# Issuing the value weights of self-attention from ScalarE's queue in a decoder layer on 8 cores

## The edit

One load is issued from another queue. SyncE still waits for the key weights (`wk_in`), and then goes straight to the context and the stream. ScalarE waits for the key weights too, after it has brought its table of functions, and issues the value weights itself; then it goes on with the queries' copy.

```diff
@@ block.sync
             query_weights(1, 1)
             sp.wait_ge(wk_in, 16)
-            sp.dma_start(wkv[:, :, KD:2 * KD], sa_wkv[:, :, KD:2 * KD]).then_inc(wv_in, 16)
             sp.dma_start(cx_raw[:], context).then_inc(cx_in, 16)
             for n in range(NW):
                 if n >= RAWS:
@@ block.scalar
             act.dma_start(consts[:], table).then_inc(consts_in, 16)
             act.wait_ge(made, 13)
             bring_table(ACT.Exp)
+            act.wait_ge(wk_in, 16)
+            act.dma_start(wkv[:, :, KD:2 * KD], sa_wkv[:, :, KD:2 * KD]).then_inc(wv_in, 16)
             queries_scaled(0)
             keys_in_blocks()
             exponentials(0)
```

## The computation

```python
x = layernorm(x + self_attention(x, Wq, Wk, Wv, Wo))            # 32 heads of 16, 8 key/value heads, rotary, causal
x = layernorm(x + cross_attention(x, context, Wq, Wk, Wv, Wo))  # 32 heads of 128, 4 key/value heads, 256 keys
x = layernorm(x + x @ base_w.T + base_b + 2 * lora(x))          # 8 experts of rank 16, the best 2 of each token

# in self_attention
q, k, v = x @ Wq, x @ Wk, x @ Wv      # Wq 512 x 512, Wk and Wv 512 x 128
q, k = rope(q), rope(k)
attn = softmax(causal(q @ k.T / 4))
return (attn @ v) @ Wo
```

## Where the time went without the edit

| what | value |
|---|---|
| time, median of 3 (lowest to highest) | 135.75 us (135.29 to 136.28) |
| profiled execution, its own time | 135.79 us |
| its span, slowest core (core 7) | 134.0 us |
| spans of the eight cores | 132.6 to 134.0 us |
| PE busy | 126.5 us, 94% |
| POOL busy | 105.6 us, 79% |
| ACT busy | 95.6 us, 71% |
| DVE busy | 86.1 us, 64% |
| granted clock of PE, by core | 0.990 to 0.999 |
| landing of a `wkv` load (two, 256 KB each), median | 5.9 us |

### Its profile

One profiled execution on the slowest core, in us unless ns is written; L12 is line 12 of the kernel. 1 busy time (PEld: TensorE's weight loads), 2 busy tenths in 40 slices (PEclk: granted clock), 3 DMA queues, 4 the chain that ended last, 5 costly groups with the idle time before them and its releaser, 6 DMA issues.

```text
span 134.0 us, 2514 instructions; the slowest of 8 cores (132.6 to 134.0 us)
## 1 busy us (share of the span) xinstructions
PE 126.5 (94%) x845; PEld 103.4 (77%) x845; DVE 86.1 (64%) x205; ACT 95.6 (71%) x236; POOL 105.6 (79%) x109
## 2 busy tenths in 40 slices
PE   7789999999999999999999999999999999999950
PEld 2377777657888889898899899888999889875740
DVE  0044889648222468787867677787897878727852
ACT  3003989967898899998887986999987544424472
POOL 7000699999999999999999999999999999930000
PEclk9999999999999999999999999999999999999999
DMA  4857999999885485486576386576475000000002
GB/s 120 181 175 228 269 295 219 348 315 328 362 301 183 157 298 186 157 281 191 154 286 201 135 298 186 164 284 198 142 288 169 0 0 0 0 0 5 0 0 78
DMA packets 5682, 24.06 MB, mean 180 GB/s; under 512 B 675, under 2 KB 1955, under 8 KB 3366
## 3 DMA queue, kind: packets, MB, share of 16 engines
q1 hardware_dynamic: 5382, 23.75, 55.4%
q10 hardware_dynamic: 288, 0.15, 0.4%
HBM read 23.64 MB, written 0.26 MB: 178 GB/s over the span
## 4 chain that ended last, share of the span: by engine, by line
PE 85%; DMA 9%; DVE 2%; SPq 1%; issue 1%; ACT 0%; DVEq 0%
PE bank L405 58%; PE bank L396 12%; DMA wkv<-in_wkv 9%; PE bank L540 3%; PE bank L505 3%; PE bank L774 3%; PE bank L483 2%; PE bank L420 1%; PE bank L444 1%; PE bank L760 1%; PE bank L764 1%; PE bank L472 1%; PE bank L778 1%; SPq L294 1%; ACT pt L791 0%
## 5 line engine op out<-in xcount | busy, mean ns | idle before, releaser
L367 POOL TENSOR_TENSOR wl<-raw,wh 128x512 fp32r<-128x512 f32 x72 | 90.2, 1290 | 0.5
L791 ACT ACTIVATE wh<-raw 128x512 fp32r<-128x512 f32 x66 | 36.7, 635 | 1.8 <-DMA raw<-in_stream 1.2
L791 ACT ACTIVATE xpth<-bank 128x512 fp32r<-128x512 f32 x16 | 9.6, 602 | 11.6 <-PE bank L396 11.6
L405 PE MATMUL bank<-wh,xtl 128*128 128x512 f32 x40 | 17.0, 426 | 0.0
L405 PE MATMUL bank<-wh,xth 128*128 128x512 f32 x40 | 15.8, 394 | 0.0
L405 PE MATMUL bank<-wl,xth 128*128 128x512 f32 x40 | 15.7, 393 | 0.0
L883 ACT ACTIVATE bank<-bank,xmax 128x256 f32<-128x256 f32 x32 | 14.4, 453 | 0.0
L1146 DVE TENSOR_SCALAR xp<-bank,xsum 128x256 f32<-128x256 f32 x32 | 14.0, 480 | 0.6
L1006 DVE TENSOR_TENSOR xptl<-bank,xpth 128x512 fp32r<-128x512 f32 x16 | 11.0, 688 | 3.7 <-ACT xpth L791 3.7
L1137 DVE TENSOR_REDUCE xmax<-bank 128x2 f32<-128x512 f32 x16 | 11.0, 686 | 3.7 <-PE bank L405 3.7
L405 PE MATMUL bank<-wl,xoh 128*128 128x512 f32 x32 | 13.0, 405 | 0.0
(11 more groups left out here) (156 smaller groups left out, 286.0 us busy)
## 6 DMA issues: line engine op xcount, KB each, us to landing
raw<-in_stream SPq DMA_DIRECT2D x17, 1024.0 KB, 5.5
raw<-in_stream SPq DMA_DIRECT2D x4, 512.0 KB, 10.3
wq<-in_wq SPq DMA_DIRECT2D x4, 256.0 KB, 3.8
wo<-in_wo SPq DMA_DIRECT2D x1, 1024.0 KB, 10.6
raw<-in_lora SPq DMA_DIRECT2D x1, 528.0 KB, 3.6
wkv<-in_wkv SPq DMA_DIRECT2D x2, 256.0 KB, 5.9
xt<-in_xt SPq DMA_DIRECT2D x1, 256.0 KB, 2.9
cx_raw<-in_context SPq DMA_DIRECT2D x1, 256.0 KB, 5.8
```

Source lines behind the costliest of these rows:

```text
L367: pool.tensor_tensor(piece(wl, n, j), piece(raw, n, j), piece(wh, n, j).bitcast(F32), ALU.subtract).then_inc(w_split, 1)
L405: mm = pe.matmul(o, l, r, start=(first and i == 0), stop=(last and i == len(ops) - 1), skip_group_check=True)
L791: return act.activation(o, i, ACT.Copy, scale=scale)
```

## Measured

The kernel now needs 6.8% more time.

| what | before | after |
|---|---|---|
| time, median (lowest to highest) | 135.76 us (135.29 to 137.81) | 145.13 us (144.90 to 146.12) |
| ratio, 95% interval | | 1.068 (1.065 to 1.071) |
| span of the profiled execution, slowest core | 134.0 us | 143.1 us |
| spans of the eight cores | 132.6 to 134.0 us | 134.4 to 143.1 us |
| granted clock of PE, by core | 0.990 to 0.999 | 0.961 to 0.994 |

The kernel became 6.8% slower; 135.6 us had been forecast. Every one of the eight executions after has its slowest core at 143 us or more, but not always the same core.

A forecast was written before the change was run, and what follows sets the result against it. PE was taken to bound the kernel, with 85% of the chain of waits. From 135.75 us, 0.15 us was taken off for PE's wait and nothing for POOL, giving about 135.6 us, between 134.8 and 136.3 us.

The forecast's parts named there:

- PE bounds the kernel: Whole kernel: PE has 85% of the chain of waits; the rest is mostly the loading of `wkv` at the start.
- ScalarE pays nothing for the issue: Start of the kernel: ScalarE gains an issue of about 0.55 us but is idle until 10.34 us, so no cost.
- The step that failed: Load of the value weights: same issue moment, own queue, landing no later; could directly win PE's wait of 0.47 us.
- The strongest case for slower: Start: value weights take DMA share from the last query weights; 1 us delay there reaches ScalarE's copy, giving 136.5 us.
- The gain that was to be absorbed: PE's 0.47 us wait for the value weights: mostly absorbed by waiting for ScalarE, 0 to 0.2 us counted.
- ScalarE works without a gap there: ScalarE is busy from exponentials at 13.42 us through the values' copy to those at 16.59 us, which need only scores.
- POOL's earlier start: POOL's start at 14.62 us moves forward by up to 0.6 us; not on the chain, so nothing counted.
- The range: Whole kernel: predicted time between 134.8 and 136.3 us, with chance 0.90 of staying within 1%.

## Review

### Why the prediction was wrong

The main cause: the value weights lost their place ahead of the stream of large blocks. Loaded as 512 packets of 512 bytes from ScalarE's queue, they share each DMA engine with SyncE's queue, whose packets are up to 8 KB, and land after 7.6 to 13.9 us instead of 3.8 to 5.8 us. With the same bytes from the same queue in 2 KB rows, a quarter of the packets, the kernel took 1.0045 times what it took before (0.9993 to 1.0096; 1.007 by the median of all its executions), against 1.068 with the change.

Point by point:

- That PE bounds the kernel, and that the loading of the projections' weights carries the rest of the chain at the start, held. It should have been read as a warning: the load stands in the chain with no slack beyond ScalarE's few tenths, so a delay of it passes to the end.
- That ScalarE pays nothing for the issue held. It took 0.66 us at 7.12 us, and ScalarE had nothing to do until 9.42 us.
- The step that failed is the sentence that the value weights leave at the same moment, on a queue of their own, "and should land no later than before, probably earlier". They landed 7.1 us later on the slowest core, after 13.9 us instead of 5.8 us. A queue of its own was taken for a share of its own. What a small transfer has on a shared queue is its place in the order; on its own queue it gets turns, and on the engines that end last a turn is one packet, of 512 bytes from one queue and of 4 or 8 KB from the other. There the trace shows one 512-byte packet every 0.33 us beside 8 KB packets, and every 0.18 us beside 4 KB packets. An estimate from these figures: the 32 value packets of an engine need 5.8 us beside 4 KB packets and 10.5 us beside 8 KB packets, and their first packet came 2.8 us after the issue, so 8.6 to 13.3 us. Measured: 7.1 to 14.5 us in the two kernels that have these loads. The lower ends lie below the estimate, which fits that early on the small packets went at over two for one of the other queue.
- The strongest case for slower, with 136.5 us, had the right mechanism, two queues sharing the DMA engines, with the wrong loser: it let the value weights win and the query weights lose. The last query weights were in time (on core 7 PE's matmuls on them show no wait), and the small packets on the second queue lost.
- The gain that was to be absorbed, 0.47 us, never arose. That ScalarE works without a gap there was right, but this speaks only of an earlier landing; the later one cost in full, 7.1 us on the slowest core.
- The clock was left out. On the slowest core PE idled 8.1 us, the granted clock fell to 0.50, and the same work took 5.06 us instead of 2.68 us. With PE kept busy through the wait on matmuls that nothing reads, this work took 2.68 us again although the weights landed later still. That is 2.4 of the 9.1 us by which the slowest core's span grew.
- POOL's earlier start brought nothing, as predicted: it then waited 10.4 us for ScalarE.
- The range was too narrow for what was not known. The profile before showed what mattered, the context and then blocks of 512 KB and 1 MB right behind the small load that was moved, and it was not used.

That the size of the packets on the other queue matters too is shown, but as the weaker part: with the stream in packets of 2 KB and the value weights as in the change the ratio was 1.038 (1.027 to 1.049). With the stream held back until the values had landed, they took 5.0 us on average from ScalarE's queue, as from SyncE's before (4.9 us), so the queue itself is not slow; that kernel took 1.030 times (1.021 to 1.040) for the output weights, which then came late.

The page "DMA: Bandwidth & Descriptors" of the Trainium skill, section "Queues, rings and completion order", says that each engine goes round the queues it has work for, a packet at a time, and the section "Issuing engines are not separate DMA queues" says that issuing from several engines only saves the time of the issue. The trace agrees with the turns on the engine that ended last on core 4, eight times in a row. Where the first section lets one such turn hold some 9 to 17 descriptors (here one for each row), that trace shows one row in a turn: single 512-byte packets 0.33 us apart; the measurement decides.

Open: why landings differ so much between the cores of one execution (7.6 to 13.9 us), and from one execution to the next, and why one to four of a core's engines end up to 5.7 us behind the others. The records of single packets do not name their engine, so the turns are read only where one or a few engines still carried value weights. Why the small packets went at over two for one before that is open too; strict turns of one packet would not give it.

### What to carry to other kernels

Before a small load that something waits for is moved to a second queue, count its packets and the size of those that run on the other queue: on a shared queue it keeps its place ahead of what is issued later, on its own its last engines got one small packet for each large one, and the load is there only when the last engine is done. If it has to move, make its rows long on both sides first, or keep bulk transfers back until it has landed, and then see which load behind them becomes the next wait. A wait of some microseconds on TensorE has to be priced with the clock that it loses, here 2.4 us on top of a wait of 8.1 us.

### What the runs showed of the hardware

- 512 packets of 512 bytes landed in 3.8 to 5.8 us from the queue that also carried the stream behind them, in 4.5 to 5.5 us from the other queue with the stream held back, and in 7.1 to 14.5 us from the other queue beside the stream, in the two kernels that have it so.
- On the last engine still loading, one 512-byte packet went every 0.33 us beside 8 KB packets of the other queue (0.31 us each), and every 0.18 us beside 4 KB packets (0.16 us each). With all engines loading it was 3406 small packets to 1520 of the other queue over the eight cores.
- The sixteen parts of one load need not end together: on the slowest core twelve were there by 15.4 us and the last four from 19.9 to 21.1 us.
- The same 256 KB in 128 packets of 2 KB landed in 5.2 to 9.0 us beside that stream. The issue itself also became shorter on the issuing queue, 0.36 us instead of 0.62 to 0.67 us.
- Once TensorE's clock had fallen to 0.50, it was still there while the engine was busy again (from 22 to 26 us, after 8.1 us without work); eight matmuls that took 1.16 us took 2.08 us.
